# Another order of TensorE's steps in the last two layers: the projection three groups ahead, the turn of x3 two ahead

### What is the reference?

```python
x = x + L0(x)      # base linear layer and a low-rank mix of 8 experts
x = x + L1(x)      # top-2 gated MLP of 8 experts, and a shared one (inner size 512)
# L2: each example has its own mixed 128x128 matrix
masked_w = weight * mask[None]
w_bot = einsum("bg,got->bot", cond, masked_w)
x = x + einsum("bnt,bot->bno", x, w_bot) + bias
# L3: one expert for each example, by argmax of cond (inner size 256)
e = argmax(cond, -1)
up   = einsum("bsd,bhd->bsh", x, W_up[e]) + b_up[e]
gate = einsum("bsd,bhd->bsh", x, W_gate[e]) + b_gate[e]
x = x + einsum("bsh,bdh->bsd", silu(up) * gate, W_down[e]) + b_down[e]
```

### Which lines change?

In the rounds over q TensorE now does `up_gate3(q)`, `project2(q + 3)`, `down3(q - 2)`, `turn_hidden(q - 1)`, `turn(q + 2)`. Ahead of the shared expert's last down matmul it also does `turn(1)` and `project2(2)`. VectorE's `keep_x3` moves one group ahead to match, and ScalarE's order in a round becomes silu, copy of the turned hidden values, copy of the turned x3. No step is added or taken out.

```diff
--- before.py
+++ after.py
@@ -479,12 +479,13 @@
                 nc.scalar.copy(ht[q % 2], pu[q % 2][:, 0:I3]).then_inc(ht_ready, 1)
 
             turn(0)
+            turn(1)
             for q in range(NG):
-                if q + 1 < NG:
-                    turn(q + 1)
+                silu(q)
                 if q:
                     turn_hidden(q - 1)
-                silu(q)
+                if q + 2 < NG:
+                    turn(q + 2)
             turn_hidden(NG - 1)
 
         @block.vector
@@ -689,6 +690,7 @@
             dve.wait_ge(sh_u, LATE + 1)
             V.tensor_tensor(hb[0][:], pu[0][:], gl[0][:], ALU.mult).then_inc(sh_h, 1)
             keep_x3(1)
+            keep_x3(2)
 
             dve.wait_ge(sh_d, LATE + 1)
             V.tensor_tensor(x2[:, HT:T], pg[1][:], x2[:, HT:T], ALU.add).then_inc(x2_ready, 1)
@@ -696,8 +698,8 @@
             dve.wait_ge(in_b3, 16 * B)
             for q in range(NG):
                 add_bias3(q)
-                if q + 2 < NG:
-                    keep_x3(q + 2)
+                if q + 3 < NG:
+                    keep_x3(q + 3)
                 if q >= 2:
                     finish3(q - 2)
                 mult3(q)
@@ -882,22 +884,24 @@
             project2(0)
             project2(1)
             turn(0)
+            turn(1)
+            project2(2)
 
             pe.wait_ge(sh_h, LATE + 1)
             mm(pg[1][:], shw[:, 2 * I1 + c * P:2 * I1 + (c + 1) * P], hb[0][:], start=True, stop=True).then_inc(sh_d, 1)
             pe.wait_ge(sh_gelu, LATE + 1)
             for q in range(NG):
                 up_gate3(q)
-                if q + 1 < NG:
-                    if q == 0:
-                        pe.wait_ge(x2_ready, 3)
-                    turn(q + 1)
-                if q + 2 < NG:
-                    project2(q + 2)
+                if q == 0:
+                    pe.wait_ge(x2_ready, 3)
+                if q + 3 < NG:
+                    project2(q + 3)
                 if q >= 2:
                     down3(q - 2)
                 if q >= 1:
                     turn_hidden(q - 1)
+                if q + 2 < NG:
+                    turn(q + 2)
             down3(NG - 2)
             turn_hidden(NG - 1)
             down3(NG - 1)
```

### What did one profiled run look like?

One profiled execution on the slowest core, in us unless ns is written; L12 is line 12 of the kernel. 1 busy time (PEld: TensorE's weight loads), 2 busy tenths in 40 slices (PEclk: granted clock), 3 DMA queues, 4 the chain that ended last, 5 costly groups with the idle time before them and its releaser, 6 DMA issues.

```text
span 122.0 us, 3306 instructions
## 1 busy us (share of the span) xinstructions
PE 116.3 (95%) x948; PEld 82.3 (67%) x948; DVE 79.3 (65%) x230; ACT 56.7 (46%) x104; POOL 22.1 (18%) x104
## 2 busy tenths in 40 slices
PE   6999999999999999999999999999999999999961
PEld 4433444344999969696969999999999422444430
DVE  1544699995557696778777667667675456765550
ACT  4400311127667546466564677667643624333430
POOL 3000080012222212222222222223200023112000
PEclk9999999999999999999999999999999999999999
DMA  4899999999980000039449995999999999990111
GB/s 118 304 372 403 426 429 427 419 412 404 405 194 19 5 0 5 3 85 259 115 115 207 215 343 159 198 200 357 399 320 247 390 411 409 415 350 28 43 32 38
DMA packets 14450, 29.53 MB, mean 242 GB/s; under 512 B 1728, under 2 KB 7008, under 8 KB 14432
## 3 DMA queue, kind: packets, MB, share of 16 engines
q1 hardware_dynamic: 14432, 29.31, 72.2%
HBM read 26.68 MB, written 2.62 MB: 240 GB/s over the span
## 4 chain that ended last, share of the span: by engine, by line
PE 94%; DVE 1%; issue 1%; ACT 1%; DVEq 0%; ACTq 0%
PE pg L770 17%; PE py L785 16%; PE pu L776 16%; PE pg L856 7%; PE pg L739 5%; PE py L749 5%; PE pu L742 5%; PE pm L811 3%; PE py L873 3%; PE pu L864 2%; PE pg L717 2%; PE pu L713 2%; PE pm L842 2%; PE py L730 2%; PE pm L848 1%; PE py L719 1%
## 5 line engine op out<-in xcount | busy, mean ns | idle before, releaser
L412 ACT COPY wt<-expert_sb 128x512 f32 x44 | 26.8, 618 | 14.6 <-PE pu L776 8.5
L374 POOL COPY xg<-x 128x32 f32 x88 | 14.8, 214 | 55.5 <-PE pu L776 46.2
L770 PEld LDWEIGHTS pg<-xg,wt 128*128 128x128 f32 x176 | 21.5, 192 | 3.8 <-issue 3.8
L770 PE MATMUL pg<-xg,wt 128*128 128x128 f32 x176 | 23.7, 277 | 0.0
L785 PE MATMUL py<-hb,wt 128*128 128x128 f32 x176 | 23.4, 276 | 0.0
L776 PE MATMUL pu<-xg,wt 128*128 128x128 f32 x176 | 23.2, 275 | 0.0
L604 DVE TENSOR_TENSOR hb<-pu,gl 128x512 f32<-128x512 f32 x22 | 15.2, 691 | 10.5 <-PE pu L776 7.4
L785 PEld LDWEIGHTS py<-hb,wt 128*128 128x128 f32 x176 | 21.4, 192 | 0.2
L619 DVE SCALAR_TENSOR_TENSOR x<-py,wslot,x 128x32 f32 x88 | 16.0, 244 | 8.4 <-PE py L785 7.1
L776 PEld LDWEIGHTS pu<-xg,wt 128*128 128x128 f32 x176 | 21.4, 192 | 0.0
L425 ACT ACTIVATE gl<-pg 128x512 f32<-128x512 f32 x22 | 13.1, 598 | 10.2 <-PE pg L770 9.9
(11 more groups left out here) (110 smaller groups left out, 101.9 us busy)
## 6 DMA issues: line engine op xcount, KB each, us to landing
expert_sb<-expert_dram SPq DMA_DIRECT2D x8, 768.0 KB, 12.8
arena<-l3w_dram SPq DMA_DIRECT2D x16, 384.0 KB, 12.1
expert_sb<-l3w_dram SPq DMA_DIRECT2D x16, 384.0 KB, 9.3
b<-l3b_dram SPq DMA_DIRECT2D x32, 80.0 KB, 5.5
mix_dram<-arena SPq DMA_DIRECT2D x16, 128.0 KB, 3.2
wmix<-mix_dram SPq DMA_DIRECT2D x4, 512.0 KB, 6.7
shared_sb<-shared_dram SPq DMA_DIRECT2D x1, 768.0 KB, 6.6
arena<-l2w_dram SPq DMA_DIRECT2D x1, 512.0 KB, 9.6
```

Source lines behind the costliest of these rows:

```text
L374: nc.gpsimd.tensor_copy(xg[u][:, j * S:(j + 1) * S], x1[:, ds(offs[u * GB + j], S)]).then_inc(xg_ready[u], 1)
L412: return nc.scalar.copy(wt[u][:, lo:lo + I1], exw[:, ds(e, 1), lo:lo + I1].rearrange("p o n -> p (o n)"))
L770: last = mm(pg[u][:, c * TT:(c + 1) * TT], wt[u][:, c * P:(c + 1) * P], xg[u][:], start=True, stop=True)
```

### How long did it take before?

| what | value |
|---|---|
| time, median of 3 runs | 123.27 us (123.03 to 123.47) |
| profiled execution, its own time | 123.79 us |
| its span in the trace | 122.0 us |
| TensorE busy | 116.3 us (95%) |
| VectorE busy | 79.3 us (65%) |
| ScalarE busy | 56.7 us (46%) |
| granted TensorE clock | 1.00 in each stretch from 90 us to the end |
| TensorE's share of the chain that ended last | 94% |

### What did the forecast say?

TensorE was taken to bound the last two layers. Saving 1.53 us in the rounds, less 0.35 at the front and 0.1 for ScalarE waits, from about 123.27 us gave 122.2 us, range 121.7 to 123.0.

### Faster or slower?

The edit saved 0.8% of the run time.

The kernel after the change takes 122.34 us (median of 16 runs, 121.99 to 123.12) where the kernel before takes 123.35 us (16 runs, 122.85 to 124.06). The ratio is 0.992, with a 95% interval of 0.990 to 0.994: faster by 0.8%. The profiled execution's span goes from 122.0 to 121.0 us.

The account below looks back on a forecast made before the run.

Parts of the forecast that it names:

- A change: Last two layers, TensorE going between full-array and strip steps: coming from strips costs about 0.15 us, coming back about 0.13.
- A steady round: TensorE's chain of steps in a full round of the last two layers: 0.28 us saved, from about 2.41 to 2.13.
- five turns, five projections and one down pass: Within the rounds: five turns save 0.15 us each, five projections 0.13 each, one down pass 0.13; 1.53 in all.
- The front: Ahead of the shared down step: moved steps 0.61 us, no gain; VectorE wait some 0.2 and coming from strips 0.15 lost.
- Small waits on ScalarE: ScalarE's copy of the turned x3 now stands behind silu; 0.1 us taken off the saving for small waits.
- The strongest way to the other side: ScalarE's late x3 copy holds TensorE 0.28 us beyond the saving in six rounds: near 124.9 us; chance of slower 0.09.

### Why was the prediction right?

**The main cause.** TensorE paid about 0.14 us each time it changed between full-array steps (the turns, 128 stationary columns) and steps on four column strips (projection, up and gate, down, 32 stationary columns), and the new order takes two of four such changes out of each full round. With the same work and the same look-ahead (turn and projection done one group earlier than before), rounds of two, four and six changes took 2.13, 2.42 and 2.70 us. With the turn of x3 put back between up and gate and the projection, and nothing else changed, the kernel took 123.57 us, 0.999 of the kernel before: the whole gain was gone. With before's order kept and only the turn of x3 made by four strip matmuls, it took 122.30 us, 0.988 of before. Nor is it a change between transposes and other matmuls: behind the shared expert's down matmul, which uses the full array and is no transpose, up and gate took 1.00 us as well, and behind the projection 0.86. The Trainium skill states on the page TensorEngine Tiling (Array Packing), in Key Properties, that a change of tiling mode drains TensorE. The traces agree in that each change has a price, 0.14 us; the draining itself they don't show.

**How it shows in the trace.** No change stands there as idle time. In the kernel before, TensorE stands as busy for all of the 8 us from 104 to 112 us, and a lone turn's record said 0.33 us of busy time where a second transpose behind another adds 0.11. It shows in the weight loads. In the kernel before, the timeline has the turn's load start with its matmul, after 0.84 us in which the load queue did nothing:

```profile
108.63 0.14 PEld L848 LDWEIGHTS pm<-wide_sb,xg 128*128 128x128 f32 x1 [0.84 <-issue]
108.63 0.33 PE L848 MATMUL pm<-wide_sb,xg 128*128 128x128 f32 x1
```

In the kernel after, a strip step stands behind a strip step, and its load starts 0.25 us ahead of its first matmul:

```profile
108.78 0.39 PEld L844 LDWEIGHTS pm<-wmix,x 128*32 128x32 f32 x8 [0.47 <-ACT hs L469]
109.03 0.40 PE L844 MATMUL pm<-wmix,x 128*32 128x128 f32 x8
```

The page TensorE: Matmul & The Clock Gate of the Trainium skill, under Step-by-step: what each phase is for, says that weight loads can be pulled ahead of running matmuls. Here the loads of a step of the same form were; those of the first step in the other form were not. How much of the 0.14 us is the load and how much the array running empty, no run told apart.

**Step by step.** The prediction gave 122.2 us against 123.27 before, 1.07 us less; measured were medians of 122.34 and 123.35 us, 1.01 less, and 1.07 less within the two layers.

- A change costs 0.13 to 0.15 us, read from pairs of rows in which one step stands behind different neighbours: it held, 0.14 in the runs.
- A steady round was to go from 2.41 us to 2.13: it held to the hundredth, 2.42 and 2.13 measured.
- The rounds were to save on five turns, five projections and one down pass, 1.53 us. One of the projections was counted wrongly. In the first round, where down and the turn of hidden have no work yet, there are two changes in either order: the projection took 0.22 us instead of 0.36, but the second up and gate, now behind the turn, took 0.99 where it takes 0.86 behind the projection. So 0.13 of the 1.53 could not come.
- The front: one turn and one projection moved there (0.61 us), a wait of about 0.2 for VectorE, and 0.15 for the shared down step that now comes from strips, 0.96 in all. It cost 0.81, all of it ahead of the shared down step. The 0.15 was forecast on top of 1.12 us, but those 1.12 followed idle time; from strips the step took 1.05 in the chain.
- Small waits on ScalarE: 0.1 us was taken off for them, and this term was too small. The projections of the second and third rounds took 0.42 and 0.36 us instead of 0.22 (0.20 + 0.14), since ScalarE copies the turned x3 only after silu. From the fourth round on the copy is early enough.
- A wait that the prediction didn't see went the other way. In the kernel before, the second up and gate waited for the copy of x3 turned just ahead of it, which ended at 100.68 us. From the first up and gate to the second it took 1.77 us, and 1.50 in the kernel with the turn of x3 put back between up and gate and the projection, which has the same neighbours there and that x3 turned early. So about 0.27 us of the gain is a wait that look-ahead removed, once, at the start. The chain of the kernel before there:

```profile
100.38 0.36 PE pm L842 x8
100.73 0.09 issue
100.82 1.06 PE pg L856 x8
```

- The sum: the rounds were to save 1.53 + 0.61 = 2.14 us. Less 0.13 for the projection and 0.34 for the waits, and with 0.27 more for the wait removed, this is about 1.94, as measured. Over the two layers the forecast was 1.53 - 0.35 - 0.1 = 1.08 us and 1.07 was measured, because the misses cancel. Lost against the forecast were about 0.13 (the projection), 0.24 (the waits, 0.34 where 0.1 was taken off) and 0.06 (the end of the chain); won were 0.15 (the shared down step) and 0.27 (the wait removed). That the total came so close is luck; the price of a change and the steady round are not.
- The strongest way to the other side was ScalarE's late copy of the turned x3, holding TensorE by 0.28 us in each of six rounds. With the turn two groups ahead it held only the second and the third round. With the new neighbours and the turn only one group ahead that copy did hold every round, there ahead of up and gate: 0.59 us of idle time in each steady round and 127.31 us, 1.029 of before. The look-ahead is the condition for the gain, not its source.

### What carries over to other kernels?

Where TensorE alternates between full-array steps and column strips, count the changes in a round and compare the same step behind different neighbours in the chain: the difference is the price of a change, and it is hidden in busy time. Group steps of one form, or bring the odd step into the form of its neighbours even at more instructions. When grouping moves a step next to its consumer, give it one more group of look-ahead, or the wait for the copy between them costs more than the changes did.

### What did the runs show of the hardware that was not expected?

The price falls on whichever step comes first in the other form, even the long one: up and gate took 1.00 us behind a full-array step and 0.86 behind a strip step. Both stand in the chain of the kernel with the turn of x3 put back between up and gate and the projection, first behind the shared expert's down matmul (`pg L891`), then behind the projection (`pm L844`):

```profile
98.85 1.05 PE pg L891 x2
99.91 1.00 PE pg L858 x8
100.90 0.26 PE pm L850
101.16 0.36 PE pm L844 x8
101.52 0.86 PE pg L858 x8
```

And a turn by four strip matmuls against the identity takes 0.22 us, twice the 0.11 of a transpose behind another, but less than the 0.26 of a transpose that stands alone among strips, before the step behind it is counted.
